# Graph attention on eight cores: who copies a head's eight stack pieces, SyncE's queue or POOL's

## Chip, cores and metric

The kernel runs on one Trainium2 chip, on 8 cores at once. Each core computes one of eight inputs. The metric is device time in microseconds of the slowest of the eight cores.

## What is computed

Two layers over a graph of 1024 nodes, for each `x` of shape (1024, 256). The first is attention with 8 heads of width 32, masked by the adjacency matrix; the second sums messages along the edges. Each is added to its input and normalised over the 256 features.

```python
q, k, v = (split_heads(h @ W.T + b) for W, b in ...)        # 8 heads of 32
scores = einsum('bhqd,bhkd->bhqk', q, k) / sqrt(32)
attn = softmax(where(adj == 0, -inf, scores), axis=-1)
x = layernorm(x + merge(attn @ v) @ Wo.T + bo)
mi, mj = x @ Wi.T, x @ Wj.T
x = layernorm(x + deg[:, None] * (mi + b) + adj @ mj)
```

## The kernel before

**Heads, groups and stacks.** The 8 heads lie in two groups g of four heads h. The projections of queries and keys are made for a group at once: `project_qk` (TensorE, line 594) makes a piece of 512 columns of 128 rows, 32 rows for each head. ScalarE (line 352) keeps its high part, rounded for the fast product, and VectorE (line 432) what is left, the low part. So there are four parts for each group: `hi` and `lo` of q and of k. They lie in `parts`, `k_parts1`, and, for group 1's queries, in the space of `w_sb` and `attnT` for the time being.

A score product of a head has only 32 rows to contract over, where the array has 128. So four 32-row pieces are stacked: `k_stack[g][:, h, :]` is (high, high, low, low) and `q_stack[g][:, h, :]` is (high, low, high, low), and one product over 128 rows then gives high times high, high times low, low times high and low times low in one sum. Each of a head's eight pieces is a DMA within SBUF of 32 partitions x 1024 columns (128 KB). Two queues issue them: `stack(eng, by_pool)` (lines 188 to 201, all DMAs on line 201) is run by SyncE and by POOL, over g, then h, then the pieces n = 0 to 7 (four of k, four of q); `POOL_STACKS` says which n are POOL's, SyncE takes the others. Ahead of a group's first head each queue waits for the parts (`lo_made`). The landing of a head's pieces counts on `sp_stacked[g][h]` and `pool_stacked[g][h]`, one semaphore for each head and queue, and `wait_stacked` waits for both.

**SyncE's queue in order.** Weights and the transposed input; its 40 stack pieces; a wait for the value projections; the adjacency tiles 2 and 3 (line 219; 512 KB each, into the space of `xT_sb`); a wait for all stacks of group 1; tiles 4 and 5; x, the output weights and biases, w; tiles 6 and 7; the output. **POOL's queue in order:** adjacency tiles 0 and 1, its 24 stack pieces, then small work on VectorE's row sums (`guard_cols`, lines 274 to 282) and on the normalisation, and the loads of the transposed adjacency near the end.

**The main loop.** 64 units u, each one head against one tile of 128 queries: u // 8 % 2 is the group, u % 8 // 2 the head, and two query tiles alternate. TensorE's loop (lines 697 to 730) does in step u the score product of unit u (line 727, two halves of 512 keys), turns the probabilities of unit u - 3 (line 716, eight transposes), and multiplies by the values for unit u - 11 (line 679). VectorE (line 504) scales and masks the scores and takes the row's extreme; ScalarE (line 405) takes the exponential. The turned probabilities are kept by ScalarE (line 391, first half) and VectorE (line 524 or ScalarE's 394, second half). TensorE waits for the stacks of a head before units 0, 2, 4, ... 14 (`wait_stacked` at an even u below 16), and puts the four value projections (line 608) behind steps 1, 3, 5 and 7.

**The adjacency tiles.** ScalarE turns tile t to bf16 with a row sum (`degree(t)`, line 357), VectorE makes the mask of it (line 446). `ADJ_STEPS` puts tile 2 at step 11 and tile 3 at step 13 of ScalarE's loop; the instruction waits for the tile's landing, and all of ScalarE's later work, the turned halves that TensorE waits for among it, stands behind it. The masks of tiles 2 and 3 are needed from unit 16 on.

Of the kernel before, what the change touches and what calls it, by code (L numbers as in the profile page):

```python
# [17 lines left out]
HG = P // DH  # L18
# [4 lines left out]
STACKS = 4  # L23
# [23 lines left out]
QK_PIECES = tuple((kind, g, half) for g in range(G) for kind in "kq" for half in range(2))  # L47
V_PIECES = ((0, 0), (0, 1), (1, 0), (1, 1))
V_STEPS = (1, 3, 5, 7)
POOL_STACKS = (1, 4, 6)  # L50

ADJ_STEPS = (None, None, 11, 13, 26, 29, 34, 44)

# [20 lines left out]
def gnn_layers(nc, x, xT, adj, adjT, ident_in, wqT, bq, wkT, bk, wvT, bv, woT, bo, wijT, bias, out):  # L74

    with ExitStack() as ctx:
# [3 lines left out]
        def sem(name):  # L80
            return ctx.enter_context(nc.semaphore(name))
# [67 lines left out]
        def stack_parts(kind, g):  # L149

            high, less = hi[kind, g], lo[kind, g]
            return (high, less, high, less) if kind == "q" else (high, high, less, less)
# [10 lines left out]
        sp_stacked = [[sem(f"sp_stacked{g}{h}") for h in range(HG)] for g in range(G)]  # L163
# [24 lines left out]
        def stack(eng, by_pool):  # L188

            for g in range(G):
                for h in range(HG):
                    copies = [(kind, j, part) for kind in "kq" for j, part in enumerate(stack_parts(kind, g))]
                    for n, (kind, j, part) in enumerate(copies):
                        if (n in POOL_STACKS) == by_pool:
                            dst, made = (q_stack[g], 4) if kind == "q" else (k_stack[g], 2)
                            if h == 0:
                                eng.wait_ge(lo_made, 4 * g + made)
                            landed = (pool_stacked if by_pool else sp_stacked)[g][h]  # L200
                            eng.dma_start(dst[j * DH:(j + 1) * DH, h, :].bitcast(F32), part[h * DH:(h + 1) * DH, :].bitcast(F32)).then_inc(landed, 16)  # L201

        def wait_stacked(eng, g, h):
            eng.wait_ge(sp_stacked[g][h], (2 * STACKS - len(POOL_STACKS)) * 16)
            eng.wait_ge(pool_stacked[g][h], len(POOL_STACKS) * 16)

# [3 lines left out]
        def _(sp):  # L210
# [18 lines left out]
            load_weight(wv_sb, wvT, wv_in)  # L229

            stack(sp, False)

            sp.wait_ge(v_made, len(V_PIECES))
# [26 lines left out]
        def _(pool):  # L260
# [5 lines left out]
            pool.wait_ge(half_made, 1)  # L266

            stack(pool, True)

            def guard_cols(o):  # L270
# [512 lines left out]
```

## Time and profile before

| what | value |
|---|---|
| median of three runs, slowest core | 228.17 us (227.31 to 228.49) |
| the profiled execution, span of its slowest core (core 5) | 226.7 us; the page gives no other time of it |
| spans of its eight cores | 221.8 to 226.7 us |
| TensorE matmul busy | 202.9 us (89%) |
| VectorE, ScalarE busy | 143.8 us (63%), 144.6 us (64%) |
| POOL busy | 50.7 us (22%) |
| chain that ended last | TensorE 69%, SyncE's queue 16% (all but 1% of it line 201), DMA 7% |
| POOL's software queue | 2592 packets, 8.39 MB |
| SyncE's queue | 7408 packets, 13.37 MB |

The span reaches from a core's first to its last instruction. Busy shares are means over stages with different limits, and what bounds a stage has to be read from its waits. The chain of waits is followed back from the last instruction, at each step to what released it.

### The profile page before, as it was taken

What the parts mean: (1) busy time and instruction counts of PE and PEld (TensorE: products, weight loads), DVE (VectorE), ACT (ScalarE), POOL (GpSimd) and SP (SyncE); (2) the same over time, 40 slices, a digit from 0 to 9 for tenths busy, and PEclk for the clock granted to TensorE, in tenths of its full rate; (3) what the DMA queues carried; (4) which work ended last, traced back from release to release, by engine and by line L of the source; (5) the groups of instructions that cost most, each with busy time, mean ns of one, the idle gap of its engine ahead of it and who ended that gap; (6) DMA issues with size and microseconds to landing.
All of it is one profiled execution on the core that took longest, in us unless ns stands there. A gap on an engine that the chain in (4) does not pass through costs nothing.

```text
span 226.7 us, 4122 instructions; the slowest of 8 cores (221.8 to 226.7 us)
## 1 busy us (share of the span) xinstructions
PE 202.9 (89%) x1504; PEld 136.6 (60%) x1504; DVE 143.8 (63%) x287; ACT 144.6 (64%) x262; POOL 50.7 (22%) x93
## 2 busy tenths in 40 slices
PE   6379934799879999999999999999999999999990
PEld 5134433688546666667666566666655767568890
DVE  0103472367969988887989578799757876052573
ACT  2114640468779888978998777999867697111132
POOL 0020963000001008104103000410380033502043
PEclk9958996799999999999999999999999999999997
DMA  4775799899699700000000000000069700000014
GB/s 109 158 239 130 165 270 228 192 211 210 158 308 303 276 2 3 0 0 3 1 3 1 1 3 0 0 0 3 0 158 325 262 3 1 3 0 0 3 46 139
DMA packets 10595, 22.22 MB, mean 98 GB/s; under 512 B 1872, under 2 KB 5712, under 8 KB 10576
## 3 DMA queue, kind: packets, MB, share of 16 engines
q1 hardware_dynamic: 7408, 13.37, 21.4%
q0 software_dynamic: 2592, 8.39, 13.3%
q10 hardware_dynamic: 576, 0.20, 1.0%
q8 instruction: 12, 0.20, 0.4%
q14 instruction: 7, 0.06, 0.1%
HBM read 12.52 MB, written 1.05 MB: 60 GB/s over the span
## 4 chain that ended last, share of the span: by engine, by line
PE 69%; SPq 16%; DMA 7%; ACT 2%; issue 2%; DVE 1%; POOL 1%; POOLq 0%; DVEq 0%; ACTq 0%
PE turned L716 24%; SPq L201 15%; PE pv L679 15%; PE scores L727 10%; PE scores L687 5%; DMA xT_sb<-xT_dram 5%; PE turned L638 3%; PE misc L618 3%; PE misc L638 3%; DMA xT_sb<-adj_dram 3%; PE turned L594 2%; PE pv L594 2%; PE misc L627 1%; PE misc L646 1%; ACT mask L357 1%
## 5 line engine op out<-in xcount | busy, mean ns | idle before, releaser
L504 DVE CUSTOM_DVE_ANT_0 ring<-scores,mask 128x1024 f32<-128x1024 f32 x64 | 77.6, 1213 | 15.6 <-PE scores L727 15.5
L716 PE MATMUL turned<-ident,ring 128*128 128x128 f32 x512 | 80.4, 281 | 2.9 <-ACT probsT L391 2.5
L716 PEld LDWEIGHTS turned<-ident,ring 128*128 128x128 f32 x512 | 58.8, 142 | 33.3 <-issue 27.9
L405 ACT ACTIVATE ring<-ring,low 128x1024 f32<-128x1024 f32 x64 | 73.4, 1147 | 4.7 <-DVE low L504 4.7
L727 PE MATMUL scores<-k_stack,q_stack 128*128 128x512 f32 x128 | 61.4, 485 | 8.5 <-issue 8.3
L391 ACT ACTIVATE probsT<-turned 128x512 f32<-128x512 f32 x64 | 38.1, 595 | 25.2 <-PE turned L716 20.7
L524 DVE COPY probsT<-turned 128x512 f32<-128x512 f32 x47 | 32.5, 690 | 23.2 <-PE turned L716 22.7
L679 PE MATMUL pv<-probsT,v_rows 128*32 128x256 f32 x512 | 39.9, 390 | 0.0
L727 PEld LDWEIGHTS scores<-k_stack,q_stack 128*128 128x128 f32 x128 | 24.7, 194 | 9.7 <-issue 9.2
L277 POOL TENSOR_TENSOR guard<-sums,recip 128x8 f32<-128x8 f32 x8 | 1.6, 205 | 85.1 <-DVE recip L533 85.1
L679 PEld LDWEIGHTS pv<-probsT,v_rows 128*32 128x32 f32 x512 | 10.6, 108 | 15.4 <-issue 14.4
L394 ACT ACTIVATE probsT<-turned 128x512 f32<-128x512 f32 x17 | 10.2, 598 | 3.7 <-PE turned L716 2.8
L405 ACT ACTIVATION_READ_ACCUMULATOR ring<-ring,low 128x1 f32 x64 | 12.4, 194 | 0.0
L419 ACT ACTIVATE rows<-rows,shift,rstd 128x256 f32<-128x256 f32 x7 | 3.9, 595 | 7.7 <-POOL shift L334 7.7
L687 PE MATMUL scores<-parts,q_stack 128*128 128x256 f32 x56 | 8.4, 292 | 0.0
L369 ACT ACTIVATE parts<-turned 128x256 fp32r<-128x256 f32 x4 | 1.5, 384 | 10.4 <-PE turned L638 10.4
L274 POOL TENSOR_SCALAR sums<-low 128x8 f32<-128x8 f32 x8 | 2.0, 249 | 25.6 <-DVE low L504 25.6
L618 PE MATMUL misc<-wo_sb,attnT 128*128 128x256 f32 x32 | 7.6, 379 | 0.0
L687 PEld LDWEIGHTS scores<-parts,q_stack 128*128 128x128 f32 x56 | 7.2, 191 | 0.5 <-issue 0.5
L638 PE MATMUL misc<-w_sb,x1T 128*128 128x512 f32 x16 | 7.5, 592 | 0.0
L288 POOL TENSOR_TENSOR rstd<-var_eps,neg_half 128x2 f32<-128x2 f32 x4 | 2.9, 724 | 20.5 <-DVE var_eps L468 20.5
L638 PE MATMUL turned<-w_sb,x1T 128*128 128x512 f32 x16 | 7.5, 599 | 0.0
(95 smaller groups left out, 208.5 us busy)
## 6 DMA issues: line engine op xcount, KB each, us to landing
xT_sb<-adj_dram SPq DMA_DIRECT2D x4, 512.0 KB, 8.1
q_stack<-adjT_dram POOLq DMA_DIRECT2D x4, 512.0 KB, 7.6
k_stack<-adjT_dram POOLq DMA_DIRECT2D x4, 512.0 KB, 11.5
k_stack<-parts SPq DMA_DIRECT2D x12, 128.0 KB, 4.3
k_stack<-k_parts SPq DMA_DIRECT2D x12, 128.0 KB, 2.4
rows<-adj_dram POOLq DMA_DIRECT2D x2, 512.0 KB, 4.4
q_stack<-parts SPq DMA_DIRECT2D x8, 128.0 KB, 5.1
q_stack<-parts POOLq DMA_DIRECT2D x8, 128.0 KB, 5.3
```

What stands on the lines that cost most here:

```text
L201: eng.dma_start(dst[j * DH:(j + 1) * DH, h, :].bitcast(F32), part[h * DH:(h + 1) * DH, :].bitcast(F32)).then_inc(landed, 16)
L391: nc.scalar.activation(turned_place(t, 0), turned[0][:, :].rearrange("p (k n) -> p k n", n=P), ACT.Copy).then_inc(turned_kept[0], 1)
L394: nc.scalar.activation(turned_place(t, 1), turned[1][:, :].rearrange("p (k n) -> p k n", n=P), ACT.Copy).then_inc(turned_kept[1], 1)
L405: act.activation(ring[:, e % RING, :], ring[:, e % RING, :], ACT.Exp, bias=low[:, e:e + 1], scale=-1.0, accum_out=sums[:, e // OCT % 2, e ...
L504: nc.vector.tensor_tensor_reduce(ring[:, e % RING, :], scores[:, e % 2, :], mask[:, query_tile(e), :], -SCALE, 3e38, ALU.add, ALU.min, low ...
L524: nc.vector.tensor_copy(turned_place(t, 1), turned[1][:, :].rearrange("p (k n) -> p k n", n=P)).then_inc(turned_kept[1], 1)
L618: mm = nc.tensor.matmul(misc[:, j * D:(j + 1) * D], attnT[:, p % 2, g, j * P:(j + 1) * P], wo_sb[:, g, :], start=(g == 0), stop=(g == G - 1))
L638: mm = nc.tensor.matmul(mlp_banks[t][:, :], x1T[:, t // 2 % 2, c, t % 2 * P:(t % 2 + 1) * P], w_sb[:, c, :], start=(c == 0), stop=(c == DC ...
L679: mm = nc.tensor.matmul(pv[h * DH:(h + 1) * DH, 0:2 * P], v_rows[o % 2][:, k, h * DH:(h + 1) * DH], turned_of(o, h, k), start=(k == 0), st ...
L687: mm = nc.tensor.matmul(agg[t], edges[j][:, t * P:(t + 1) * P], msg[j][:, part * D:(part + 1) * D], start=(j == 0 and part == 0 and (t % 2 ...
L716: mm = nc.tensor.transpose(turned[j][:, c * P:(c + 1) * P], ring[:, t % RING, k * P:(k + 1) * P], ident[:, :])
L727: mm = nc.tensor.matmul(scores[:, u % 2, j * HALF:(j + 1) * HALF], q_stack[g][:, h, q * P:(q + 1) * P], k_stack[g][:, h, j * HALF:(j + 1) ...
```

## The change

POOL takes the pieces n = 1, 3, 5, 7 and SyncE n = 0, 2, 4, 6, where POOL had 1, 4, 6 and SyncE the other five. `wait_stacked` counts by `len(POOL_STACKS)` and follows by itself: 64 on either semaphore, where it was 80 and 48. POOL also waits ahead of each head from the third on (counted over both groups) until SyncE's pieces of the head two before have landed.

```diff
-POOL_STACKS = (1, 4, 6)
+POOL_STACKS = (1, 3, 5, 7)
+POOL_AHEAD = 2
...
             for g in range(G):
                 for h in range(HG):
+                    if by_pool and HG * g + h >= POOL_AHEAD:
+                        before = HG * g + h - POOL_AHEAD
+                        eng.wait_ge(sp_stacked[before // HG][before % HG], (2 * STACKS - len(POOL_STACKS)) * 16)
                     copies = [(kind, j, part) for kind in "kq" for j, part in enumerate(stack_parts(kind, g))]
                     for n, (kind, j, part) in enumerate(copies):
                         if (n in POOL_STACKS) == by_pool:
```

## Rows read from the trace of the kernel before

**Rows 1.** Spans of the cores, with the mean granted TensorE clock.

```profile
core 0: 222.5 us, clock 0.963
...
core 5: 226.7 us, clock 0.963
```

**Rows 2.** Chain that ended last, core 5: start us, us, what.

```profile
24.37 1.32 SPq L201
...
42.09 1.53 SPq L201
...
43.67 0.58 SPq L201
...
57.91 0.57 SPq L201
...
58.53 6.23 DMA xT_sb<-adj_dram
```

**Rows 3.** ScalarE's mask of adjacency tile 2: core 5, then core 0.

```profile
64.78 1.06 ACT L357 ACTIVATE mask<-xT_sb 128x1024 bf16<-128x1024 int32 x1 [1.49 <-DMA xT_sb<-adj_dram]
...
60.58 1.05 ACT L357 ACTIVATE mask<-xT_sb 128x1024 bf16<-128x1024 int32 x1
```

**Rows 4.** TensorE in order of time, core 5: start, us, what, idle before.

```profile
12.56 3.78 PE L594 MATMUL pv<-xT_sb,wk_sb 128*128 128x512 f32 x4 [3.73 <-DMA xT_sb<-xT_dram]
...
37.04 1.19 PE L727 MATMUL scores<-k_stack,q_stack 128*128 128x512 f32 x2 [6.48 <-issue]
...
38.73 0.78 PE L727 MATMUL scores<-k_stack,q_stack 128*128 128x512 f32 x1
...
40.01 0.78 PE L727 MATMUL scores<-k_stack,q_stack 128*128 128x512 f32 x1
...
45.72 0.47 PE L727 MATMUL scores<-k_stack,q_stack 128*128 128x512 f32 x1 [1.83 <-issue]
...
49.84 0.60 PE L716 MATMUL turned<-ident,ring 128*128 128x128 f32 x4
...
50.51 0.60 PE L716 MATMUL turned<-ident,ring 128*128 128x128 f32 x4
...
63.17 0.48 PE L727 MATMUL scores<-k_stack,q_stack 128*128 128x512 f32 x1
...
66.56 0.63 PE L716 MATMUL turned<-ident,ring 128*128 128x128 f32 x4 [1.67 <-ACT probsT L391]
```

**Rows 5.** POOL in order of time, core 5.

```profile
34.86 0.97 POOL L201 DMA_DIRECT2D q_stack<-w_sb  x2
54.48 0.25 POOL L274 TENSOR_SCALAR sums<-low 128x8 f32<-128x8 f32 x1 [18.65 <-DVE low L504]
```

**Rows 6.** Windows, core 5: us; PE, PEld, DVE, ACT, POOL busy; PEclk, DMA share, GB/s.

```profile
28.00:43.50 15.50, 9.02 (x50) 8.15 (x49) 6.53 (x12) 5.38 (x9) 5.89 (x13) 0.78 0.98 236
43.50:60.50 17.00, 14.49 (x107) 12.23 (x105) 12.18 (x21) 12.43 (x22) 0.25 (x1) 1.00 0.86 198
...
46.00:59.00 13.00, 12.67 (x95) 10.94 (x94) 9.99 (x17) 10.35 (x18) 0.25 (x1) 1.00 0.93 211
...
34.00:37.00 3.00, 0.00 (x0) 0.00 (x0) 0.00 (x0) 0.00 (x0) 1.83 (x4) 0.78 0.99 199
```

**Rows 7.** Windows of core 5 where the granted clock rises again.

```profile
18.00:20.00 2.00, 2.00 (x6) 0.79 (x5) 0.00 (x0) 0.69 (x1) 0.51 (x1) 0.84 0.41 92
...
42.00:44.00 2.00, 1.90 (x15) 1.66 (x13) 0.56 (x3) 0.19 (x3) 0.00 (x0) 0.87 0.68 170
```

**Rows 8.** TensorE in order of time, core 0, unit 2.

```profile
34.31 1.19 PE L727 MATMUL scores<-k_stack,q_stack 128*128 128x512 f32 x2 [6.49 <-DMA q_stack<-parts]
```

**Rows 9.** Window of core 0 where the granted clock rises again.

```profile
38.00:40.00 2.00, 2.00 (x16) 2.00 (x15) 1.23 (x2) 1.39 (x3) 0.00 (x0) 0.78 0.92 201
```

**Rows 10.** TensorE in order of time, core 4, unit 4.

```profile
42.77 0.47 PE L727 MATMUL scores<-k_stack,q_stack 128*128 128x512 f32 x1 [3.15 <-issue]
```

**Rows 11.** Window of core 4 behind it.

```profile
42.00:48.00 6.00, 5.22 (x42) 4.90 (x42) 3.67 (x6) 3.82 (x7) 0.00 (x0) 1.00 0.92 210
```

## The prediction

> **What bounds the kernel now.** I read the spans of the cores first, then the chain of waits in order of time, then TensorE's own timeline, and last the windows on the DMA engines and on the clock. The metric is the slowest core, here core 5 [rows 1]. In the chain [rows 2] the reader should see a long run of issues on SyncE's queue from line 201 (17.9 to 58.5 us), then one DMA (adjacency tile 2, 58.53 plus 6.23 us), then ScalarE's mask of that tile (line 357, at 64.78), and then TensorE. From there TensorE hardly stops. The mask of tile 2 is the pivot: it starts at 64.78 on core 5 and at 60.58 on core 0 [rows 3], and the span [rows 1] less that start is 161.9 us on both (the other six cores give 161.9 to 162.0). Whatever is won before that mask but doesn't move the mask is worth nothing; whatever is lost behind it is lost in full. On core 5 ScalarE waited 1.49 us for that tile; on core 0 it didn't wait [rows 3].
>
> TensorE's timeline [rows 4] shows three holes on core 5: 6.48 us before unit 2 (head 1's stacks, until 37.04), 1.83 us before unit 4 (head 2's, until 45.72), and 1.67 us before 66.56, which is the mask of tile 2 seen from TensorE. The first two lie ahead of the pivot and only decide how early TensorE comes to stand before it.
>
> **SyncE's column of issues.** Before 24.37 SyncE has issued six pieces. Then come ten issues of 1.3 to 2.3 us each, the last at 42.09, and after them 24 of 0.57 or 0.58 us with 0.04 between, the last at 57.91 [rows 2]. So ten pieces took 19.3 us (24.37 to 43.63, 1.93 each) and 24 took 14.8 us (43.67 to 58.49, 0.618 each). The slow part goes with POOL's 24 pieces, two of which POOL issues in 0.97 us, up to 35.8 [rows 5]; they are still in flight for some us then. The ten slow pieces cost 10 x (1.93 - 0.618) = 13.1 us more than free ones; spread over POOL's 24 pieces that is 0.545 us for each. This is my estimate of what a POOL piece takes from SyncE.
>
> **The change part by part.** (1) SyncE issues 32 pieces, not 40. One of the eight, head 0's third key piece, was issued ahead of the wait for head 0's query parts, so it saves nothing. By 24.37 SyncE has issued five; 27 are left instead of 34. Saved: 7 x 0.618 = 4.3 us. (2) POOL moves 32, not 24. Eight more at 0.545 us: 4.4 us back on SyncE. End of the column: 24.37 + 27 x 0.618 + 32 x 0.545 = 58.5 us, against 58.49. So tile 2's load is issued when it was: 0.0 us. (3) Bounds for that term. From 28 us to 60.5 the DMA engines moved 15.5 us at 236 GB/s, with both queues at work, and 17 us at 198 GB/s; SyncE alone runs at 211 GB/s in full flow, at 0.93 busy [rows 6]: 7.02 MB in all. All of it at 236 GB/s takes 29.7 us, 2.8 us less than now. At 199 GB/s, which both queues together gave from 34 to 37 us [rows 6], it takes 35.3 us, 2.8 us more. The value 0.0 is nearest to the row of SyncE's own pace, and both ends are kept. (4) POOL's issues: eight more at 0.49 us are 3.9 us, and POOL's wait for SyncE's head before last now paces it. Head 7 can be issued when head 5's pieces of SyncE have landed, some eight SyncE issues before the end, or 53.5 us plus a landing (under the 3.6 us from head 2's last issue to TensorE); POOL is through by about 59 us. Behind it stands POOL's line 274, which ran at 54.48 [rows 5]; who needs it is VectorE's reciprocal at step 13, which lies behind TensorE's 66.56. Over 7 us of slack cover it. The last POOL pieces land near 60 to 62 us, beside tile 2's load; their 0.545 us each is already in the sum.
>
> (5) **What is late next.** The stacks of the early heads come sooner, since POOL no longer copies group 1 while SyncE is on head 1. With SyncE's pace of 1.93 us, three more pieces of head 1 and four of head 2 after 24.37 end at 37.9 us; 3.6 us from the end of head 2's last issue (right ahead of 42.09) to TensorE (45.72) gives unit 4 at 41.5 us, 4.2 us earlier. At the mean pace of the new column, 34.1 / 27 = 1.26 us, it would be 36.9 and TensorE itself would be the limit. The other cap is head 6: SyncE's last piece of it is issued four pieces before the end and lands at about 58.4, against unit 12's 63.17 now [rows 4], so unit 12 can be at most 4.8 us earlier. At the low end, TensorE at half clock needs 6.9 us from unit 2 to unit 4 as now, and unit 2 waits until 35.6: unit 4 is then 3.2 us earlier. So TensorE stands before the mask not for 1.67 us but for 1.67 + (3.2 to 4.8) = 4.9 to 6.5 us.
>
> (6) **The price of that standing still.** The hole of 6.5 us before unit 2 was followed by half clock (1.2 GHz), and that lasted on after TensorE had resumed: on core 5 the window 42 to 44 gives a granted clock of 0.87, so it was at half until 42.5, 5.5 us after 37.04; on core 0 the window 38 to 40 gives 0.78, so until 38.9, 4.6 us after 34.31 [rows 4, 7, 8, 9]. In the start-up core 5 stood 3.73 us until 12.56 and ran at half until 18.6, as 18 to 20 gives 0.84: 6.0 us [rows 4, 7]. A hole of 3.15 us on core 4 (until 42.77) was not followed by a fall, 42 to 48 gives 1.00 [rows 10, 11]. A hole of 4.9 to 6.5 us lies above the one that didn't and above the shortest of these that did. Ahead of the pivot a half clock was covered by waits for stacks; behind it nothing covers it, as in the chain TensorE follows on TensorE. A half step of four transposes and a score product takes 1.28 us at half clock (38.73 to 40.01) and 0.67 us at full (49.84 to 50.51) [rows 4]: 0.48 us are lost in each us. For 4.6 to 6.0 us that is 2.2 to 2.9 us; I take 5.1 us, the mean of the two holes of this size, and 2.4 us.
>
> **The sum.** Stacks 0.0, POOL's extra issues 0.0, earlier heads 0.0, clock +2.4 us: core 5's span goes from 226.7 to 229.1 us. The median of the runs, 228.17 us, is 1.4 us above the profiled span (the page gives no other time of that execution), so I predict 228.17 + 2.4 = 230.6 us. About 0.5% (1.1 us) is what a measurement of this kernel can tell from no change.
>
> A rule of the Trainium skill bears on term (3), and doesn't enter the sum. "DMA: Bandwidth & Descriptors", section "Rules for kernel authors", says that spreading DMAs over several issuing engines gives no bandwidth, as all run on the same DMA engines, and saves issue time alone. The rows agree in part: 236 GB/s with both queues against 211 with SyncE's. By the rule all 7.02 MB go at 211 GB/s and the column ends 0.8 us later, which gives 231.4 us.
>
> **The rivals.**
> A, faster copying with the same clock loss: both queues always busy at 236 GB/s, tile 2 up to 2.8 us earlier, 228.17 - 2.8 + 2.4 = 227.8. For it: SyncE alone leaves its engines 7% idle. Against: POOL sleeps part of each head. 0.16.
> B, the other sign: the stacks end sooner and the clock stays up, 228.17 - 2.8 = 225.4 us. It turns on the hole before tile 2's mask, at TensorE's 66.56: if it stays under about 3.2 us (core 4's row), the half clock isn't paid. That asks that the early heads gain under 1.5 us, or that TensorE is itself late there. 0.12.
> C, both queues hinder each other all the time: 199 GB/s, 228.17 + 2.8 + 2.4 = 233.4 us. For it: the window at 34 us. Against: over POOL's whole time the rate was 236. 0.09.
> D, the wait hardly binds and nothing moves: the pivot stays at 64.8 and the hole is no longer than 3 us, 228.2 us. For it: SyncE paces POOL only if POOL is over two heads ahead, and term (3) is 0.0. Against: POOL's last issue now is at 35.8 while SyncE is on head 2. 0.11.
>
> **How the numbers follow.** My forecast has 0.52, its own range is 229.8 to 231.6 (the clock's ends, 2.2 and 2.9 us, and half a us of the stacks). Slower by over 0.5% is the forecast and C, 0.61. Within 0.5% are D and most of A, 0.24. Faster is B and the rest of A, 0.15. The range leaves out C's far end and most of B: 226.6 to 232.5.
>
> **What would show it.** Right: line 201's issues on SyncE end within 1 us of 58.5 and show slow issues all along, not only until 43.6; TensorE's holes before units 2 and 4 shrink; the one before tile 2's mask grows to 5 us or more; the granted clock falls to half there, and span less the mask's start grows from 162 to about 164.4 us on the slow cores. Wrong: a mask of tile 2 that starts over 1.5 us away from 64.8 less the core's start-up delay (term 3), a hole under 3.2 us (term 5), or a long hole with the clock at 1.00 behind it (term 6).

## The result, and the profile after

The changed kernel takes 229.22 us (median of ten runs, 227.94 to 230.81), the kernel before 228.06 us (ten runs); the ratio is 1.0074, with a 95% interval of 1.0049 to 1.0098. A second measurement of the same two gave 1.0068 (1.0032 to 1.0104). Ratios and means over runs, here and below, leave out slow runs, most of them with the cores of one die longer than the other's at a lower granted clock. By the ratios the change makes it slower by 1.6 to 1.7 us; the medians of all runs lie 1.2 and 1.3 us apart. The forecast was 2.4 us.

In the profile after, core 1 is the slowest (the spans; [rows 1] are those of before):

```profile
core 0: 226.3 us, clock 0.964
core 1: 229.0 us, clock 0.952
...
core 4: 223.9 us, clock 0.953
```

The chain of waits of core 1 answers to [rows 2] (the stack issues, line 201 before, are line 205 now). SyncE's column of issues is still there, and tile 2's load stands behind it:

```profile
23.16 1.28 SPq L205
...
33.27 0.58 SPq L205
...
34.51 2.17 SPq L205
...
52.49 2.41 SPq L205
...
57.23 0.58 SPq L205
57.85 5.88 DMA xT_sb<-adj_dram
```

The slow issues of 1 to 2.4 us no longer end at 43.6; they come in bunches up to 56 us, between bunches of 0.58 us. The column ends 57.81 - 21.26 = 36.6 us after head 0's first query piece; before it was 58.49 - 22.52 = 36.0 us on core 5. POOL's timeline shows why there are bunches. POOL waits 5.34 us for SyncE's pieces, then issues two heads in one go:

```profile
33.66 0.97 POOL L205 DMA_DIRECT2D k_stack<-parts  x2 [5.34 <-DMA q_stack<-parts]
34.62 0.97 POOL L205 DMA_DIRECT2D q_stack<-parts  x2
35.59 0.97 POOL L205 DMA_DIRECT2D k_stack<-k_parts  x2
36.55 0.97 POOL L205 DMA_DIRECT2D q_stack<-attnT  x2
43.13 0.97 POOL L205 DMA_DIRECT2D k_stack<-k_parts  x2 [5.61 <-DMA q_stack<-parts]
...
50.15 0.97 POOL L205 DMA_DIRECT2D q_stack<-attnT  x2
```

TensorE's timeline of core 1 answers to [rows 4]. The hole before unit 2 has gone from 6.5 to 3.34 us, the one before unit 4 has closed, and the one before tile 2's mask has grown from 1.67 to 6.54 us. Behind it two half steps are 1.28 us apart (66.26 to 67.54), as at half clock before:

```profile
33.47 0.84 PE L731 MATMUL scores<-k_stack,q_stack 128*128 128x512 f32 x2 [3.34 <-issue]
...
65.53 1.08 PE L720 MATMUL turned<-ident,ring 128*128 128x128 f32 x4 [6.54 <-ACT probsT L395]
66.26 0.78 PE L731 MATMUL scores<-k_stack,q_stack 128*128 128x512 f32 x1
...
67.54 0.78 PE L731 MATMUL scores<-k_stack,q_stack 128*128 128x512 f32 x1
```

The windows of core 1 give the clock (the column after POOL's busy time), which in [rows 7, 9] had been low only ahead of the mask. It falls inside the hole and is at half until 71.6 us, 6.1 us after TensorE resumed; the last two columns are the DMA share and GB/s:

```profile
58.00:60.00 2.00, 0.99 (x11) 0.27 (x9) 1.77 (x3) 0.00 (x0) 0.00 (x0) 1.00 0.71 123
60.00:62.00 2.00, 0.00 (x0) 0.00 (x0) 0.06 (x2) 0.00 (x0) 0.00 (x0) 0.83 1.00 219
...
64.00:66.00 2.00, 0.47 (x3) 0.51 (x4) 0.00 (x0) 2.00 (x4) 0.00 (x0) 0.50 1.04 291
...
70.00:72.00 2.00, 2.00 (x12) 1.55 (x14) 0.51 (x3) 1.59 (x3) 0.10 (x1) 0.61 1.02 226
72.00:74.00 2.00, 2.00 (x20) 1.41 (x12) 1.75 (x4) 1.03 (x4) 0.00 (x0) 1.00 0.47 70
```

ScalarE's mask of tile 2 on cores 1 and 0, where [rows 3] had an idle time of 1.49 us and none:

```profile
63.75 1.06 ACT L361 ACTIVATE mask<-xT_sb 128x1024 bf16<-128x1024 int32 x1 [6.56 <-DMA xT_sb<-adj_dram]
...
62.06 1.06 ACT L361 ACTIVATE mask<-xT_sb 128x1024 bf16<-128x1024 int32 x1 [5.92 <-DMA xT_sb<-adj_dram]
```

Span less mask is 165.2 us on core 1 and 164.3 us on core 0, where it was 161.9. That sum has two parts, and the second was not in the forecast. VectorE's last instruction on core 5 before, and on core 1 after:

```profile
223.66 0.41 DVE L582 TENSOR_SCALAR rows<-rows,moments,rstd 128x256 f32<-128x256 f32 x1 [0.68 <-POOL rstd L330]
```

```profile
225.28 0.41 DVE L586 TENSOR_SCALAR rows<-rows,moments,rstd 128x256 f32<-128x256 f32 x1 [0.68 <-POOL rstd L334]
```

From its start to the end of the span it was 226.7 - 223.66 = 3.0 us, and it is 229.0 - 225.28 = 3.7 us. From the mask to it: 158.9 us before, 161.5 us after.

The same quantities as means over the eight cores of each profiled execution, worked out from those rows of every core; "column" runs from head 0's first query piece to the end of SyncE's last stack issue, "head 2" and "mask" are the landing of its pieces and the start of tile 2's mask after the same mark. A hole of under 1 us counts as 0. "Three, wait, masks later" is the execution of e8r_three_later. In the kernels whose masks are at steps 14 and 15, the mask's own columns can't be set beside the others.

```
kernel                   column  head 2  tile 2 lands   mask   mask to   last to   largest hole
                                         after column          last DVE  the end   before the mask
before                    36.3    23.2       4.5        41.5    158.9      3.1      0 to 1.7
changed                   35.3    14.6       5.9        41.3    160.8      3.7      4.2 to 6.5
changed, again            34.8    14.2       6.7        41.5    160.9      3.7      4.6 to 7.1
fill of 76                35.6    14.3       5.9        41.5    159.4      3.7      0 to 3.9
fill of 112               34.7    14.7       6.4        41.1    159.7      3.7      0
split only                35.4    24.9       4.7        43.9    158.9      3.7      0
wait only                 34.6    14.1       5.1        39.7    160.8      3.2      2.9 to 7.0
five by POOL, no wait     33.0    19.9       5.1        40.0    158.9      4.4      0
before, masks later       36.0    22.5       5.0         -        -        3.2      0
changed, masks later      34.7    14.6       6.6         -        -        3.7      0
  again                   35.6    14.2       6.0         -        -        3.7      0
three, wait, masks later  35.0    14.3       5.2         -        -        3.1      0
two, wait, masks later    35.1    15.2       5.0         -        -        3.1      0 to 1.4
```

### The profile page after: what moved, and what is told of

Its sections match the earlier page's. It is cut to its first block, busy times and chain, and to the rows that moved or that the text cites. A ratio compares the mean times of both kernels' runs of the same rounds, so it can differ in the third digit from the quotient of the medians.

```text
span 229.0 us, 4123 instructions; the slowest of 8 cores (221.7 to 229.0 us)
## 1 busy us (share of the span) xinstructions
PE 207.1 (90%) x1504; PEld 139.1 (61%) x1504; DVE 143.9 (63%) x287; ACT 144.9 (63%) x262; POOL 54.6 (24%) x101
## 4 chain that ended last, share of the span: by engine, by line
PE 70%; SPq 16%; DMA 7%; ACT 2%; issue 2%; DVE 1%; POOL 1%; POOLq 0%; DVEq 0%; ACTq 0%
PE turned L720 25%; SPq L205 15%; PE pv L683 15%; PE scores L731 10%; PE scores L691 5%; DMA xT_sb<-xT_dram 4%; PE turned L642 3%; PE misc L622 3%; PE misc L642 3%; DMA xT_sb<-adj_dram 3%; PE turned L598 2%; PE pv L598 2%; PE misc L631 1%; PE misc L650 1%; ACT mask L361 1%
## 5 line engine op out<-in xcount | busy, mean ns | idle before, releaser
L720 PE MATMUL turned<-ident,ring 128*128 128x128 f32 x512 | 82.4, 286 | 7.6 <-ACT probsT L395 7.4
L720 PEld LDWEIGHTS turned<-ident,ring 128*128 128x128 f32 x512 | 60.1, 144 | 38.6 <-issue 32.8
L731 PE MATMUL scores<-k_stack,q_stack 128*128 128x512 f32 x128 | 62.6, 494 | 3.5 <-issue 3.3
L731 PEld LDWEIGHTS scores<-k_stack,q_stack 128*128 128x128 f32 x128 | 25.3, 198 | 4.8 <-issue 4.3
L361 ACT ACTIVATE mask<-xT_sb 128x1024 bf16<-128x1024 int32 x4 | 4.2, 1046 | 6.6 <-DMA xT_sb<-adj_dram 6.6
```

Source lines behind the costliest of these rows:

```text
L720: mm = nc.tensor.transpose(turned[j][:, c * P:(c + 1) * P], ring[:, t % RING, k * P:(k + 1) * P], ident[:, :])
L731: mm = nc.tensor.matmul(scores[:, u % 2, j * HALF:(j + 1) * HALF], q_stack[g][:, h, q * P:(q + 1) * P], k_stack[g][:, h, j * HALF:(j + 1) ...
```

## Experiments

The theory: the change brings the early heads forward but not tile 2, so TensorE stands before tile 2's mask, and the half clock that follows is paid behind it. The rivals: the loss behind the mask has another cause; moving pieces to POOL is what costs; the wait doesn't bind.

**e1_fill: keep TensorE at work in the hole.** The products write a PSUM bank whose content is no longer needed.

```diff
+FILLS = 76
...
+                if u == 13:
+                    pe.wait_ge(v_kept, 3)
+                    for _ in range(FILLS):
+                        nc.tensor.matmul(misc[:, 0:P], warm_up[:, :], warm_up[:, :], start=True, stop=True)
                 multiply(u, 0)
```

> The changed kernel with 76 small products of the zeroed warm-up tile on TensorE ahead of step 13, some 4 us of work in the hole before tile 2's mask; all else as changed. Clock theory (the loss behind the mask is TensorE at half clock, given by the hole of 4.2 to 6.5 us): no half clock behind the mask, span less the mask's start back from 164.0-165.2 to 162.0-162.6 us on every core, the mask's start itself not moved, time about 2 us under the changed kernel, near 227.2 us, ratio to the kernel before 0.993 to 1.000. Rival (the loss behind the mask is the order of work or contention after it, not the clock): the clock stays up but span less mask's start stays at 164 us or more, and the time at 229 us.

On six of eight cores the clock stayed up and mask to last VectorE instruction was 158.9 to 159.0 us, as before the change. One is core 0, whose window from 56 to 76 us has a granted clock of 1.00:

```profile
56.00:76.00 20.00, 17.40 (x189) 12.55 (x187) 11.74 (x22) 12.88 (x25) 1.05 (x3) 1.00 0.81 219
```

On cores 5 and 6 the fill left 2.0 and 3.9 us open; there the clock fell and the same distance was 160.3 and 161.3 us. Core 6:

```profile
62.00:72.00 10.00, 7.88 (x46) 5.58 (x46) 4.10 (x8) 7.74 (x14) 0.82 (x2) 0.66 0.96 247
```

Core 2 stood as long as core 5, and its clock stayed up: 158.9 us from the mask on, against core 5's 160.3. TensorE behind the mask, core 2 and then core 5:

```profile
63.89 0.63 PE L725 MATMUL turned<-ident,ring 128*128 128x128 f32 x4 [2.18 <-ACT probsT L396]
...
65.64 0.78 PE L725 MATMUL turned<-ident,ring 128*128 128x128 f32 x4 [2.03 <-ACT probsT L396]
```

The one kernel thus holds both cases, with the same order of work and on these two cores with the same hole: the difference of 1.4 to 2.4 us behind the mask goes with the clock and not with the order of work or the length of the wait. The span less the mask's start came to 162.6 us, not 162.0: the 0.65 us at the end are another thing. The ratio was 1.0012 (0.9969 to 1.0054), above the 0.993 to 1.000 expected, and an interval too wide to tell it from either kernel.

**e1b_fill_more: 112 products.** The same edit with 112.

> As the fill before, with 112 small products (6.5 us at the 58 ns each that 76 took), so that nothing of the hole is left open. Clock theory: no half clock behind the mask on any core, from the mask to the last VectorE instruction 158.9 us wherever the fill ends before the mask does, and up to 2.3 us more where it doesn't (the fill is then itself late); time 1 to 2 us under the changed kernel, ratio to the kernel before 0.994 to 1.002. Rival (products of zeros don't hold the clock up, and the first fill worked by chance): half clock on several cores and a time as the changed kernel's.

No core fell to half clock behind the mask. Three had 158.9 us to the last VectorE instruction, the five others 159.6 to 161.1 us, since the fill of 6.4 us outlasted the wait there. Ratio 0.9997 (0.9970 to 1.0025), beside 1.0068 for the changed kernel on the same chip: work of no use, put into the hole, gives back 1.6 us.

**e2_split_only and e3_wait_only: the two parts apart.** The first takes the three lines of the wait out of the changed kernel, the second puts the old pieces back:

```diff
-POOL_STACKS = (1, 3, 5, 7)
+POOL_STACKS = (1, 4, 6)
```

> The four-and-four split without POOL's wait. Pace theory (a POOL piece takes from SyncE about what it saves): SyncE's column from head 0's first query piece to its end stays at 35 to 37 us, and POOL runs ahead as before, so heads 1 and 2 land late (over 13 and over 21 us after that mark); TensorE's hole before the mask stays under 3 us, no half clock behind it, span less mask's start 162 us, time 228 us, ratio 0.997 to 1.004. Rival (moving pieces to POOL is itself what costs): the column ends 1 us or more later and the time is as the changed kernel's, 229 us.

> POOL's wait alone, with the old split of five and three. Theory (the wait is what brings the early heads forward, and with them the hole and the clock loss): head 2 lands at least 4 us sooner than before, the hole before tile 2's mask is over 4 us on most cores, half clock behind it, span less mask's start over 164 us, time 229 to 231 us, ratio 1.004 to 1.015; SyncE's column ends up to 2 us later than with four and four, as POOL rests longer. Rival (the wait alone doesn't bind, it takes both parts): nothing moves, 228 us.

The split alone: ratio 1.0101 (1.0067 to 1.0134), where 0.997 to 1.004 was expected. In its time the rival came true, that moving pieces to POOL is itself what costs; it can't be told from the changed kernel's 1.0074, as the intervals overlap and the chips differ. The rival's way to it, a column longer by 1 us or more, didn't. There was no hole before the mask and no half clock behind it, as expected. But head 2 landed 24.9 us after the mark, 1.7 us later than before, so TensorE was itself late, and ScalarE began the mask without any wait, 2.4 us later than before. TensorE on core 0, and that core's mask:

```profile
36.36 1.19 PE L728 MATMUL scores<-k_stack,q_stack 128*128 128x512 f32 x2 [6.20 <-DMA q_stack<-parts]
47.52 0.77 PE L728 MATMUL scores<-k_stack,q_stack 128*128 128x512 f32 x1 [4.21 <-issue]
```

```profile
67.23 1.05 ACT L358 ACTIVATE mask<-xT_sb 128x1024 bf16<-128x1024 int32 x1
```

Without a wait POOL issues all its pieces while SyncE is on the early heads, and here they are 32 and no longer 24; that this is what made head 2 late is argued. The column itself was 1.0 us shorter. The last part, 3.7 us, came with the split.

The wait alone: ratio 0.9999 (0.9955 to 1.0043), where 1.004 to 1.015 was expected. Its mechanism is as expected: head 2 lands 9 us sooner, holes of 2.9 to 7.0 us before the mask, half clock behind it, 1.9 us lost there. TensorE on core 2:

```profile
65.29 1.09 PE L720 MATMUL turned<-ident,ring 128*128 128x128 f32 x4 [5.41 <-ACT probsT L395]
```

But tile 2's mask began 1.8 us sooner after the mark (39.7 for 41.5), as the column was 1.7 us shorter, and that pays for the clock. I had expected a column up to 2 us longer than the changed kernel's. It was shorter by 0.2 to 0.8 us, and tile 2 landed 0.9 to 1.6 us faster behind it. So, by one profiled execution of this kernel and two of the changed one, the fourth piece is a loss where there is a wait: with it the mask comes 1.6 to 1.8 us later than with the wait alone.

**e4_mask_later and e5_mask_later_before: two adjacency tiles later.** The edit is the same in both, in the changed kernel and in the kernel before:

```diff
-ADJ_STEPS = (None, None, 11, 13, 26, 29, 34, 44)
+ADJ_STEPS = (None, None, 14, 15, 26, 29, 34, 44)
```

> The changed kernel with the masks of tiles 2 and 3 at ScalarE's steps 14 and 15, not 11 and 13. Theory (the early heads' gain of 5 to 6.5 us is real and is thrown away in the wait for tile 2): three more steps of 2.06 us fit before the wait, the hole goes to under 1.5 us, no half clock, and the time falls by the hole and the clock loss, to 221 to 223.5 us, ratio 0.970 to 0.980. Rival (the stacks' end bounds TensorE anyway, or VectorE's masks come too late for unit 16): a hole of 3 us or more opens at units 14 to 16 and the time is 225 us or above.

> The kernel before with the masks of tiles 2 and 3 at steps 14 and 15. Theory (before, TensorE comes late to the mask and gains only its small hole there; the early heads' gain is the change's): the holes of 0.5 to 1.7 us on the slow cores go, the others gain nothing, time 0 to 1.7 us less, ratio 0.993 to 1.000, some 5 us above the changed kernel with the same edit. Rival (the later mask is worth the same without the change): ratio 0.975.

In the changed kernel: ratio 0.9729 (0.9676 to 0.9783). ScalarE waits at most 0.9 us for the tile, TensorE has no hole over 1 us in front of it and no half clock behind. In the kernel before: ratio 0.9974 (0.9945 to 1.0003). So the early heads' gain is real and is the change's; it is worth some 4 to 6 us (1.6 to 2.4% between the two kernels with later masks, with the second measurement, 0.9813, below). That it comes with the wait and not with the split, the kernels with the old split and the later masks show further down. At step 11 the wait for tile 2 takes all of it and the clock takes more. ScalarE on core 0 of the first:

```profile
63.77 1.06 ACT L361 ACTIVATE mask<-xT_sb 128x1024 bf16<-128x1024 int32 x1 [0.90 <-DMA xT_sb<-adj_dram]
```

**c_changed: the changed kernel once more.** No edit.

> The changed kernel as it is, again, beside the others on one chip. Both theories: ratio to the kernel before 1.004 to 1.011. From its last VectorE instruction to the end of the span 3.7 us on every core, against 3.0 before, if that belongs to the kernel; 3.0 or a mixture if it belonged to the chip of the first runs.

Ratio 1.0068. The end of the span was again 3.7 us on every core, so it belongs to the kernel.

**e7_five_by_pool: the prices of a piece.** The changed kernel without the three lines of the wait, and

```diff
-POOL_STACKS = (1, 3, 5, 7)
+POOL_STACKS = (1, 3, 4, 5, 7)
```

> Five of eight pieces by POOL, three by SyncE, no wait, masks where they were. Pace theory (what a moved piece saves SyncE it costs again): SyncE's column from head 0's first query piece on still 34 to 37 us. Drain theory (the end of the span grows by 0.08 us with each DMA on POOL's queue, of which there are 50 here, 34 before, 42 in the changed kernel): 4.3 to 4.4 us from the last VectorE instruction to the end. Rival to the drain theory (3.7 us is a step, not a slope, or belongs to something else in the split): 3.7 us or 3.0.

The end of the span was 4.4 us, as the drain theory had it. Core 5, whose span is 225.6 us:

```profile
core 5: 225.6 us, clock 0.947
```

```profile
221.22 0.41 DVE L583 TENSOR_SCALAR rows<-rows,moments,rstd 128x256 f32<-128x256 f32 x1 [0.68 <-POOL rstd L331]
```

The column was 33.0 us, under the 34 to 37 expected: my price of 0.545 us for a piece on POOL's queue was too high. Without a wait 24, 32 and 40 pieces on POOL's queue gave 36.3, 35.4 and 33.0 us, so the first eight pieces moved save 1.0 us and the next eight 2.3 us. On core 5 POOL issued its last piece at 40.0 us and it landed at 54.4; between the two, with both queues' pieces in flight, the engines moved more than in [rows 6]:

```profile
40.00:54.00 14.00, 11.97 (x73) 11.06 (x74) 6.76 (x11) 7.27 (x13) 0.25 (x2) 0.76 1.01 260
```

The ratio was 0.9943 (0.9900 to 0.9987), a little faster than before. The mask comes 1.4 us sooner after the mark and the end is 1.3 us longer, which leaves 0.1 us; and over the runs on this chip the mean core takes 222.7 us in both kernels, while the slowest core goes from 225.9 to 225.0. So the gain is the slowest core's alone. No core had to wait for tile 2 here; that this is why is argued. Which of the five pieces are POOL's differs from the others as well, and that was not taken apart.

**e4r_four_later, e8_three_wait_mask, e8r_three_later, e11_two_by_pool: versions with the later masks.** All have the wait of two heads and masks at steps 14 and 15. They differ in POOL's pieces: four, (1, 4, 6) twice, (1, 5).

> The old split of five and three with POOL's wait of two heads, and the masks at steps 14 and 15. Theory (the wait alone brings the early heads; four and four adds nothing to that and costs 0.65 us at the end of the span, where POOL's queue drains): 0.3 to 1.5 us under the changed kernel with the later masks (ratio 0.973 there), so 0.966 to 0.972, and 3.0 us from the last VectorE instruction to the end. Rival (the fourth piece helps the heads along): ratio 0.973 or above.

> The changed kernel with the masks at steps 14 and 15 again, beside the next on one chip. Ratio to the kernel before 0.970 to 0.978.

> Three pieces by POOL with the wait, masks at steps 14 and 15, beside the one with four. Theory (four and four costs 0.65 us in POOL's drain and brings no head forward): 0.4 to 1.2 us under it. Rival: the two are the same within 0.2 us or the other is faster.

> Two of eight pieces by POOL (1 and 5), six by SyncE, POOL's wait of two heads, masks at steps 14 and 15. Pace theory: the column ends as with three, 34 to 37 us, as SyncE's six pieces at 0.62 us and POOL's two at 0.545 us sum to about the same. Rival (two queues are needed for the rate; SyncE alone is bound by its issues): 48 pieces at 0.62 us less the few ahead of the mark, 28 us, plus 16 x 0.545, 8.7 us, again 36 to 37 us, but later heads: hole before the masks, time 0.5 to 2 us above the kernel with three. Drain theory: 26 DMAs on POOL's queue, 2.4 us from the last VectorE instruction to the end, or 2.9 where SyncE's own wait for the output binds.

With three: 0.9750 (0.9709 to 0.9791) on one chip and 0.9759 (0.9721 to 0.9797) on another. The first missed the 0.966 to 0.972 expected and lies where the rival had it, above the 0.9729 of four pieces, though that was on another chip. Beside the second on the same chip, four gave 0.9813 (0.9775 to 0.9851), above what was expected, and two 0.9735 (0.9686 to 0.9784). Three is there 1.2 us under four, on medians of 222.3 and 223.5 us, as the theory had it; 0.6 to 0.7 of that is the end of the span. By the mean core against the kernel before on its own chip, four saved 3.9 and 3.5 us and three 5.1 us both times. Two and three can't be told apart. The column was 35 us with either. The end of the span with two was 3.1 us and not 2.4: POOL's drain was short, and SyncE's wait for the output took its place, the second case of that expectation. Core 6 of the kernel with two:

```profile
core 6: 220.8 us, clock 0.957
```

```profile
217.92 0.41 DVE L586 TENSOR_SCALAR rows<-rows,moments,rstd 128x256 f32<-128x256 f32 x1 [0.68 <-POOL rstd L334]
```

So the version that beats both kernels is the old split with the new wait and the later masks, 2.4 to 2.5% under the kernel before; two pieces do as well.

## Why the prediction was right, and where it wasn't

**The pivot held.** Mask to last VectorE instruction was 158.9 us on all eight cores before and in every kernel whose clock stayed up with the mask at step 11, but for the five cores on which the fill of 112 was itself late.

**Terms (1) and (2), the column.** Forecast 0.0 us. The mean over cores fell by 1.0 to 1.5 us, less than the bounds' 2.8. The price of a POOL piece was too high (e7). The step that was missing is behind the column: tile 2's load then landed 1.4 to 2.2 us later after SyncE's last issue than before, and in the wait-only kernel only 0.6 us. I had put POOL's last pieces "beside tile 2's load" and held them paid for. The two cancel, and the mask's start moved by -0.2 and +0.1 us. So the forecast of the mask was right by luck, by two errors that cancel. On core 0 of the changed kernel the load was issued at 55.10 and the mask began at 62.06; between them POOL's queue, whose last piece landed at 58.6 us, moved 0.33 MB (packets, MB, share of the engines):

```profile
q1 hardware_dynamic: 379, 1.29, 65.0%
q0 software_dynamic: 131, 0.33, 23.4%
```

In the mean over cores POOL's queue moved 0.19 and 0.20 MB beside that load in the two executions of the changed kernel, nothing before, and under 0.01 MB in the wait-only kernel. At the 232 GB/s of those stretches that is some 0.8 us (an estimate) of the 1.4 to 2.2. The rest stays open: on core 1 POOL moved nothing beside the load, and it still took 5.9 us.

**Term (4), POOL's extra issues at nothing, is the step that failed.** Beside VectorE's reciprocal they were indeed covered. But POOL's queue has a last instruction of its own, a drain, which grows with the number of DMAs, and the span ends on it: +0.65 us on every core. POOL's issues themselves ended at 51.1 us on core 1, and not at 59 as forecast, as it took two heads in one go.

**Term (5), the hole.** Forecast 4.9 to 6.5 us, measured 4.2 to 6.5 us and 4.6 to 7.1 us. Head 2 came 8.5 to 9.0 us sooner, where 4.2 was forecast at SyncE's pace; TensorE then was bound by itself, as the forecast had it for that case.

**Term (6), the clock.** Forecast +2.4 us, measured 1.4 to 2.7 us on single cores, 1.9 to 2.0 us in the mean. The mechanism is shown by the two fills; the size was 0.4 us too large, as the half clock lasted 4.1 us after resuming on core 0, 6.1 us on core 1 and 4.5 us in the mean of the cores, where I took 5.1.

**The sum.** The measured median, 229.22 us, lies under the forecast's own range of 229.8 to 231.6 and inside the wide one. By mean over the cores the parts are 0.0 + 1.9 + 0.65, 2.5 us, against 1.6 to 1.7 us by the ratios. That 2.5 is so near the forecast's 2.4 is luck again: the clock was put too high and the drain at nothing. Over the runs on the chip of c_changed the mean core went from 223.4 to 225.7 us, +2.3 us, and the slowest core from 226.8 to 228.7 us, +2.0 us. Which core is slowest depends on its start-up and on how fast tile 2 comes: before, that load took 6.3 us on core 5 and 3.6 us on core 3, and the slowest core was the one with the slow load. This difference of some tenths is argued, not shown.

**The rivals.** A and B had the mask moving by 2.8 us, C by as much the other way; it moved by 0.2. B's bound of 3.2 us doesn't hold: a hole of 2.9 us in the wait-only kernel (core 4) and one of 2.0 us with the fill (core 5) were each followed by 3.4 us of half clock, where holes of 2.2 us (core 2, with the fill) and 3.15 us (core 4, before) weren't. So between 2 and 3.2 us the length of a hole alone didn't decide it. D had a hole of at most 3 us, and it was 4.2 to 6.5. The DMA rule of the Trainium skill ("DMA: Bandwidth & Descriptors", section "Rules for kernel authors") is that more issuing engines bring no bandwidth and save issue time alone. The 231.4 us that I had worked out by it didn't come. In e7 the engines moved 260 GB/s over 14 us with both queues' pieces in flight, against 211 GB/s with SyncE's queue alone, and the column was 3.3 us shorter. But SyncE's issues of 128 KB each 0.618 us are 212 GB/s, so its queue alone went at the pace of its issues, and the gain can be the issue time that the rule allows; no run here tells the two apart. The kernels that have the wait agree with the rule: two, three or four pieces on POOL's queue all give 34.6 to 35.6 us.

## What to carry to other kernels

Before speeding up a feed, look for the next wait in the order of work: here the early heads arrived up to 9 us sooner and TensorE only stood longer before one mask, until that mask was moved three steps. A wait that the engine had been too late to notice costs more than its length once the engine arrives in time, since the clock falls in it and the half speed is paid where the engine is the bound. And count what a queue does at the end of the program: work moved to a queue that looks idle can lengthen the last instruction.

## What the runs showed of the hardware

POOL's last instruction in every trace is a drain that begins with its last work and ends, where no other wait ends later, 0.24 us ahead of the span's end (core 0). The views above don't show it. Its records on core 0 in four kernels, with the DMAs on POOL's queue (stack pieces, two adjacency tiles, eight of the transposed adjacency):

```
two by POOL       26 DMAs   drain 2.809 us
before            34 DMAs   drain 3.462 us
changed           42 DMAs   drain 4.117 us
five by POOL      50 DMAs   drain 4.769 us
```

That is 0.082 us for each DMA, the same over three steps of eight stack pieces. I hadn't expected a price for a DMA that landed over 160 us earlier. It shows in the span as long as SyncE's wait for the output doesn't end later; in the kernel with two, where that wait ends last, the span ended 2.9 to 3.3 us after VectorE's last instruction began.
